# Softmax of sixteen heads a tile in one step each, in place of two halves of eight

**Trace summary.** The page is one execution under the profiler, slowest core; times in us unless marked ns, Lnnn a source line. Parts: engine busy times, 40 slices in busy tenths (PEclk is TensorE's granted clock), DMA queues, the critical chain, the costliest instruction groups (busy, mean ns, idle before and its releaser), DMA issues. The chain is left out here.

```text
span 1413.3 us, 27258 instructions
## 1 busy us (share of the span) xinstructions
PE 1212.8 (86%) x8560; PEld 825.7 (58%) x8560; DVE 771.3 (55%) x2028; ACT 518.2 (37%) x1053; POOL 435.9 (31%) x559
## 2 busy tenths in 40 slices
PE   8989999796666359999999537899978999999998
PEld 4457777555444148877778323677764555555554
DVE  3257777656463426656656495688863442443431
ACT  4745555321221014543343136555542222222221
POOL 4321121157667515555555344222200000000000
PEclk9999999787877669999999869999998999999999
DMA  6199100126226355445444291000000000000000
GB/s 165 12 290 390 48 1 1 39 68 113 82 75 224 134 181 152 150 144 169 144 135 140 71 375 55 11 1 1 1 2 0 16 9 7 16 15 15 16 6 25
DMA packets 99296, 123.62 MB, mean 87 GB/s; under 512 B 32688, under 2 KB 74607, under 8 KB 99187
## 3 DMA queue, kind: packets, MB, share of 16 engines
q1 hardware_dynamic: 85363, 87.82, 20.7%
q0 software_dynamic: 13824, 34.38, 6.9%
HBM read 61.62 MB, written 64.72 MB: 89 GB/s over the span
## 5 line engine op out<-in xcount | busy, mean ns | idle before, releaser
L1706 PE MATMUL psA<-H,B 128*128 128x512 f16 x1024 | 223.5, 379 | 0.0
L1631 DVE SCALAR_TENSOR_TENSOR H<-psA,H 128x512 f16<-128x512 f32 x128 | 88.3, 690 | 209.6 <-ACT H L1674 209.6
L1387 POOL DMA_INDIRECT y_rows<-YB,pair x160 | 155.5, 972 | 151.0 <-DVE YB L1442 81.4
L1706 PEld LDWEIGHTS psA<-H,B 128*128 128x128 f16 x1024 | 100.2, 98 | 119.3
L1674 ACT ACTIVATE H<-psA 128x512 f16<-128x512 f32 x128 | 76.4, 597 | 253.7 <-PE psA L1706 253.7
L1497 PE MATMUL psH<-W,XT 128*128 x640 | 168.5, 386 | 1.1 <-issue 1.1
L1087 POOL DMA_INDIRECT x_rows<-XN,slot_s x128 | 131.8, 1029 | 80.3 <-DVE slot_s L1150 41.7
L879 ACT ACTIVATE PHT<-psT 128x512 f16<-128x512 f32 (+1 forms) x192 | 93.5, 521 | 119.2 <-PE psT L939 119.2
L820 DVE TENSOR_REDUCE mx<-psS 128x8 fp32r<-128x616 f32 x128 | 101.6, 795 | 52.3 <-PE psS L918 50.4
L827 DVE TENSOR_TENSOR PLT<-psT,PHT 128x512 f16<-128x512 f32 (+1 forms) x192 | 109.4, 596 | 25.5 <-ACT PHT L879 25.4
L1497 PEld LDWEIGHTS psH<-W,XT 128*128 128x128 f32 x640 | 111.0, 193 | 11.7 <-issue 2.6
(11 more groups left out here) (228 smaller groups left out, 2140.5 us busy)
## 6 DMA issues: line engine op xcount, KB each, us to landing
XG<-x_rows SPq DMA_DIRECT2D x160, 134.0 KB
y_rows<-zero_row SPq DMA_DIRECT2D x4, 4096.0 KB
G<-y_rows SPq DMA_DIRECT2D x7, 2048.0 KB, 10.2
x_rows<-zero_row SPq DMA_DIRECT2D x33, 134.0 KB, 6.5
X<-in_x SPq DMA_DIRECT2D x8, 512.0 KB, 9.0
QT<-in_w SPq DMA_DIRECT2D x1, 4096.0 KB
out_x<-OUT SPq DMA_DIRECT2D x8, 512.0 KB, 2.9
y_rows<-YB,pair POOLq DMA_INDIRECT x160
```

What stands on the lines that cost most here:

```text
L1387: pool.indirect_dma_start(y_rows[:, :], bass.IndirectOffsetOnAxis(ap=pair[u // HALF][:, u % HALF:u % HALF + 1], axis=0), YB[u][:], None, b ...
L1631: dve.scalar_tensor_tensor(out=H[layer][1][:, o], in0=psA[k % 4][:], scalar=0.0, in1=H[layer][0][:, o], op0=ALU.max, op1=ALU.subtract).the ...
L1706: last = pe.matmul(psA[k % 4][:], W[:, c, o * P:(o + 1) * P], src[part][:, c], start=n == 0, stop=n == 2 * n_in - 1)
```

**Starting point.**

| | us |
|---|---|
| time before, median of 3 runs (1401.76 to 1415.15) | 1406.05 |
| profiled execution, its own time | 1415.33 |
| profiled execution, span | 1413.3 |
| TensorE matmul busy in the span | 1212.8 |
| VectorE busy | 771.3 |
| ScalarE busy | 518.2 |
| maximum (VectorE), 128 instructions, mean 0.795 each | 101.6 |
| exponential (ScalarE), 128 instructions, mean 0.692 each | 88.5 |
| subtracting products (TensorE), 256 instructions | 73.5 |

**Reference program.**

```python
def attention(x, ctx, mask, Wq, bq, Wk, bk, Wv, bv, Wo, bo):    # x (4, 1024, 256), ctx (4, 77, 256)
    q = split_heads(layernorm(x) @ Wq + bq)
    k, v = split_heads(ctx @ Wk + bk), split_heads(ctx @ Wv + bv)
    scores = einsum('bhqd,bhkd->bhqk', q, k) / sqrt(16)
    scores = where(mask, -1e9, scores)                          # first attention only
    probs = softmax(scores, axis=-1)
    return x + einsum('bhqk,bhkd->bqhd', probs, v).reshape(4, 1024, 256) @ Wo + bo
x = attention(x, ...masked)
x = x + moe_ffn(layernorm(x))                                   # 32 experts, top 4, and a shared one
x = attention(x, ...)
x = x + binary_ffn(x)                                           # three layers of +1 / -1 weights
```

**Change tried.** The maximum, the group of subtracting products and the exponential are issued once a tile, for all sixteen heads. In the order of TensorE the products stand behind the third group of transposes, in that of ScalarE the exponential stands behind the third high part, in that of VectorE the maximum stands where that of the first half stood. The semaphores count once a tile.

```diff
--- before.py
+++ after.py
@@ -766,9 +766,9 @@
             for t in range(TILES - 2, TILES + 3):
                 body(t, t % 2)
-        def half(h):
-
-            return psS[:, 2 * h:2 * h + 2, 0:GW].rearrange("p r (j k) -> p r j k", k=KEYW)[:, :, :, 0:KEYS]
+        def all_heads():
+
+            return psS[:, :, 0:GW].rearrange("p r (j k) -> p r j k", k=KEYW)[:, :, :, 0:KEYS]
         def piece(u, g):
@@ -798,7 +798,7 @@
                 def stage(t, u):
                     if not below(t, 2):
-                        pool.wait_ge(scored, 2 * (t - 1))
+                        pool.wait_ge(scored, t - 1)
                     pool.tensor_copy(QS[u][:], QT[:, :, ds(t * P, P)]).then_inc(q_staged, 1)
                 stage(0, 0)
                 pool.wait_ge(loaded, 32)
@@ -812,12 +812,12 @@
             @block.vector
             def _(dve):
-                def maximum(t, u, h):
-                    dve.wait_ge(scored, 2 * t + h + 1)
-                    if h == 0 and not below(t, 2):
-                        dve.wait_ge(shifted, 2 * t - 2)
-                    m = mx[u][:, h * HH:(h + 1) * HH].rearrange("p (r j) -> p r j", r=2)
-                    dve.tensor_reduce(m, half(h), X_AXIS, ALU.max).then_inc(max_ready, 1)
+                def maximum(t, u):
+                    dve.wait_ge(scored, t + 1)
+                    if not below(t, 2):
+                        dve.wait_ge(shifted, t - 1)
+                    m = mx[u][:].rearrange("p (r j) -> p r j", r=GROUPS)
+                    dve.tensor_reduce(m, all_heads(), X_AXIS, ALU.max).then_inc(max_ready, 1)
                 def low(t, u, g):
                     lo, hi = CHUNKS[g]
@@ -846,29 +846,26 @@
                     if ok(t - 2):
                         norm(t - 2, u)
                     if ok(t + 1):
-                        maximum(t + 1, 1 - u, 0)
+                        maximum(t + 1, 1 - u)
                     if ok(t):
                         low(t, u, 0)
-                    if ok(t + 1):
-                        maximum(t + 1, 1 - u, 1)
                     if ok(t - 3):
                         residual(t - 3)
                     if ok(t):
                         low(t, u, 1)
                         low(t, u, 2)
-                for h in range(2):
-                    maximum(0, 0, h)
+                maximum(0, 0)
                 dve.wait_ge(loaded, 32)
                 dve.tensor_scalar(wo[:], wo[:], v_scale[:, 1:2], None, ALU.mult).then_inc(wo_scaled, 1)
                 steady(dve, body)
             @block.scalar
             def _(act):
-                def exps(t, u, h):
-                    act.wait_ge(shifted, 2 * t + h + 1)
-                    if h == 0 and not below(t, 2):
+                def exps(t, u):
+                    act.wait_ge(shifted, t + 1)
+                    if not below(t, 2):
                         act.wait_ge(turned, NG * (t - 1))
-                    act.activation(PR[u][:, h * HH:(h + 1) * HH, 0:KEYS].rearrange("p (r j) k -> p r j k", r=2), half(h),
+                    act.activation(PR[u][:, :, 0:KEYS].rearrange("p (r j) k -> p r j k", r=GROUPS), all_heads(),
                                    ACT.Exp, scale=SCALE).then_inc(expd, 1)
                 def high(t, u, g):
@@ -888,17 +885,14 @@
                     if ok(t):
                         high(t, u, 0)
                         high(t, u, 1)
-                    if ok(t + 1):
-                        exps(t + 1, 1 - u, 0)
                     if ok(t):
                         high(t, u, 2)
                     if ok(t + 1):
-                        exps(t + 1, 1 - u, 1)
+                        exps(t + 1, 1 - u)
                     if ok(t - 2):
                         context_out(t - 2)
                 act.wait_ge(padded, 2)
-                for h in range(2):
-                    exps(0, 0, h)
+                exps(0, 0)
                 steady(act, body)
             @block.tensor
@@ -906,7 +900,7 @@
                 def scores(t, u, b):
                     pe.wait_ge(q_staged, t + 1)
                     if not below(t, 1):
-                        pe.wait_ge(expd, 2 * t)
+                        pe.wait_ge(expd, t)
                     if masked:
                         for r in range(GROUPS):
                             pe.matmul(psS[:, r, 0:GW].rearrange("p (j k) -> p j k", k=KEYW)[:, :, 0:KEYS], ident_b[:],
@@ -918,19 +912,19 @@
                             last = pe.matmul(psS[:, r, c * 2 * KEYW:(c + 1) * 2 * KEYW], QS[u][rows, c, :],
                                              KB[rows, b, c].rearrange("p j k -> p (j k)"), start=c == 0 and not masked,
                                              stop=False, skip_group_check=True)
-                            if c == KC - 1 and r % 2:
-                                last.then_inc(scored, 1)
-
-                def shift(t, u, h):
-                    pe.wait_ge(max_ready, 2 * t + h + 1)
-                    for r in (2 * h, 2 * h + 1):
+                    last.then_inc(scored, 1)
+
+                def shift(t, u):
+                    pe.wait_ge(max_ready, t + 1)
+                    for r in range(GROUPS):
                         last = pe.matmul(psS[:, r, 0:GW].rearrange("p (j k) -> p j k", k=KEYW), minus_ident[:],
                                          mx[u][:, r * HG:(r + 1) * HG].unsqueeze(2).to_broadcast([P, HG, KEYW]),
                                          start=False, stop=True, skip_group_check=True)
                     last.then_inc(shifted, 1)
                 def turn_probs(t, u, g):
-                    pe.wait_ge(expd, 2 * t + (1 if g == 0 else 2))
+                    if g == 0:
+                        pe.wait_ge(expd, t + 1)
                     if not (below(t, 1) and g < 2):
                         pe.wait_ge(lo_out, NG * t + g - 1)
                     flat = PR[u][:].rearrange("p h k -> p (h k)")
@@ -977,19 +971,16 @@
                         turn_probs(t, u, 1)
                     if ok(t - 3):
                         project(t - 3)
-                    if ok(t + 1):
-                        shift(t + 1, 1 - u, 0)
                     if ok(t):
                         turn_probs(t, u, 2)
                     if ok(t + 1):
-                        shift(t + 1, 1 - u, 1)
+                        shift(t + 1, 1 - u)
                     if ok(t - 2):
                         turn_context(t - 2, u)
                     if ok(t - 1):
                         values(t - 1, 1 - u, b_before)
                 scores(0, 0, 0)
-                for h in range(2):
-                    shift(0, 0, h)
+                shift(0, 0)
                 for b in range(BATCH):
                     peeled = 1 if b else 2
                     for i in range(2 * peeled):
```

**Forecast.** The prediction took the chain from scores through the joined exponential to the next scores as the bound: 5.51 us a tile for 5.13, 0.38 more, 24 us over 64 tiles on 1406; forecast 1430 us, range 1413 to 1447.

**After the run.** The kernel now needs 1.2% more time.

The kernel with the change takes 1425.09 us (median of 4 runs, 1422.28 to 1427.88) against 1408.93 us (1401.76 to 1415.15) for the kernel before: a ratio of 1.0123, with a 95% interval of 1.0092 to 1.0154. It is 16 us slower.

What follows compares the result with a forecast made beforehand.

Steps and rivals of the forecast that it cites:

- The closed chain: In each tile, the next scores wait for the exponential of all heads, after maximum and four products: 5.51 us, not 5.13.
- The removal of the wait for the second maximum: On TensorE, the second pair of subtracting products would no longer wait for the second maximum; a wait of 0.27 us gone.
- the term for the four products: On TensorE after the last transposes: four subtracting products take 0.94 to 1.06 us, where two take 0.53.
- The listed terms: From scores' start: maximum ends 2.36 us, low part 3.05, transposes 3.32; then products 0.94 to 1.06, exponential 1.1 to 1.24.
- The masked attention: The first 32 of 64 tiles: mask products only stand in front of the same chain, with the same 0.38 us more a tile.
- The way to the other side: Exponential ends before TensorE finishes context and values, hiding the chain: about 1389 us; chance of faster by over 1% 0.06.

**Why the prediction was right, and where it was off.**

The main cause of the slower kernel: the next tile's scores may overwrite the four banks only when the exponential has read them all, and the change starts that exponential only after all four subtracting products, which stand behind transposes that wait for VectorE's low part. TensorE then waits for the exponential, 3.5 us in nine tiles of the second attention, where the kernel before had no such wait. With only the order turned, so that products and exponential come first, the same joined instructions took 1384.47 us, in place of 1425.09, and the two attentions 344.3 in place of 381.7 (357.9 before the change). With only the exponential joined, and all else as before, the kernel took 1430.96 us; with only the maximum joined it took 1382.9. So the loss comes from an exponential that cannot start before the last products, and from where both stand, and not from the long maximum.

**The closed chain** of scores, maximum, low part, transposes, four products, exponential and next scores was foretold as the new bound, and the trace shows each of its links. That was right. The removal of the wait for the second maximum happened too, but new waits of 0.35 us for the low part and 0.31 to 0.41 for the exponential took its place.

**The sizes.** The maximum of 1,232 elements was estimated at 1.42 us and took 1.44. The exponential was put between 1.1 and 1.24 and took 1.21. The step that failed is the term for the four products: it was put at 0.94 to 1.06 us, where two take 0.53, and they took 0.78. The start of the exponential shows the same: it came 0.57 us after the start of two products in the kernel before, and 0.83 after that of four in the kernel with the order turned. So two more products cost some 0.26 us, and not another 0.41 to 0.53. Added to it, the low part began 0.08 us before the maximum had ended. The listed terms add up to 5.40 to 5.66 us; the step from the exponential to the scores, not named among them, took 0.06. So a turn in the second attention took 5.33 us for one tile and 5.35 on average, below the 5.45 to 5.7 predicted, and the loss there was 0.26 us a tile, not 0.38.

**The masked attention** was treated as the same chain with the mask in front, and the prediction gave all 64 tiles 5.13 us, read from one tile of the second attention. Averaged over a stretch a tile of the kernel before took 5.09 us there and 5.65 in the masked attention. With the change the masked tile rose by 0.40 us to 6.05, more than the 0.26 of the other. The chain is the same with the mask's products in front, but they make the tile longer by 0.70 us in the kernel after (6.05 against 5.35) and by only 0.56 in the kernel before (5.65 against 5.09). In the kernel after they stand on the closed chain: in the rows of one tile they begin 0.15 us after the exponential ends (the scores of the second attention 0.06) and put 0.65 us ahead of the scores.

**That the total fits is in part luck.** The overestimate in the second attention is nearly made good by the masked one: 0.66 us for the two together over 32 tiles is 21 us, the stretches from first maximum to last context grew by 23 to 24, and the prediction had 24. Of these the medians show 16, two thirds of the forecast; the unchanged stage between the attentions, which took 611 to 622 us in two traces of the kernel before, took 609.7 in the trace of the one after, and why is not shown. The total of 1430 was 5 us above the measured 1425.

**The way to the other side**, that the exponential ends before TensorE is through with its other work, did not come about with this order. It does with the order turned, at 1384.47 us, near the 1389 given for it. With only the maximum joined it also holds, at 1382.9 us; that was the part of the change worth having, and the prediction, which costed the change as one piece, did not see it.

The Trainium skill, "ScalarE: Activation LUTs", section "What ACT_TABLE_LOAD costs", gives an activation with immediate scale and bias as 186 ns plus 0.833 ns an element, and an overlap of about 93 ns between two in a row. An estimate by that gives 1212 ns for the joined exponential, and 1212 is the mean measured; for 616 elements it gives 699, and 692 was measured; for a copy of 256 it gives 399, and the trace has 370 to 380, so the measured time goes there. In the kernel with only the products moved ahead the exponential began 0.10 us before the end of the copy ahead of it, which agrees with the overlap.

**What to carry to other kernels.**

Joining two halves of a step saves one fixed cost, but it also moves the start of the next step to the end of the whole; the saving here was 0.15 us for a maximum and 0.17 for an exponential, and for the exponential the lost overlap outweighed it. Before joining, write down the closed loop through each buffer that exists only once, and ask of each half what it overlaps with now. After joining, reorder each engine's instructions so that the members of that loop come first and the work of other tiles behind them: the maximum joined alone, or everything joined with that order, gave 1383 and 1384 us where the plain join gave 1425.

**What the runs showed of the hardware that was not expected.**

Four subtracting products in a row took 0.78 us in the kernel after where the second pair took 0.53 in the kernel before (its first pair 0.62), so in these rows each further one adds about 0.13 us, and the remaining 0.27 us is there once a group. An instruction on VectorE or ScalarE that had nothing left to wait for began before the one ahead of it had ended, by 0.08 and 0.10 us in two rows: in the kernel after the low part began at 986.33 with the maximum ending at 986.41, and in the kernel with only the products moved ahead the exponential began at 976.89 with the copy ahead of it ending at 976.99.
